# Four attention steps of a transformer layer in another order: weighted sum behind the scores, both query or key units behind that

## The diff under test

In steps 2 to 5 TensorE runs the weighted sum right behind the scores, then both units, then the transposes. VectorE takes both row maxima first, then the bias additions of two units, the second unit of a step being taken in the next step (that of step 5 in step 5). `late_bank` gets a further condition.

```diff
+        W_FIRST = range(2, len(AT))          # len(AT) is 6
...
         def late_bank(k):
+            if any(k == LATE_AT[step, 0] for step in W_FIRST):
+                return bank[E_BANKS[1]]
             return bank[6 if k in (1, 3) else LATE_QK_BANK]
...
# VectorE
+                if step in W_FIRST:
+                    row_max(step, 1)
+                    if step - 1 in W_FIRST:
+                        late_qk(late_unit(step - 1, 1))
+                    late_qk(late_unit(step, 0))
+                    inverse_sums(step, 0)
+                    low_oT(step - 2)
+                    if step + 1 not in W_FIRST:
+                        late_qk(late_unit(step, 1))
+                    copy_eT(step - 1)
+                    inverse_sums(step, 1)
+                    continue
...
# TensorE
                 scores(step)
...
+                if step in W_FIRST:
+                    weigh_v(step - 2)
+                    project_qk(late_unit(step, 0))
+                    project_qk(late_unit(step, 1))
+                    transpose_e(step - 1, (0,))
+                    pe.wait_ge(qk1_ready, late_unit(step, 0) - EARLY + 1)
+                    transpose_e(step - 1, (1,))
+                    continue
```

## The computation

```python
Q = (x @ Wq + bq).reshape(B, N, 16, 64).transpose(0, 2, 1, 3)   # K, V alike
scores = jnp.einsum('bhid,bhjd->bhij', Q, K)
attn = jax.nn.softmax(columns, axis=-1)      # columns: scores, all 37 tokens lie in the band
out = (attn @ V).transpose(0, 2, 1, 3).reshape(B, N, 1024) @ Wo + bo
...
h = h + ffn(layernorm(h))                    # top 2 of 8 experts, capacity, gelu
```

## The kernel as it stood

| what | value |
|---|---|
| time, median of 3 runs | 182.3 us (182.11 to 182.59) |
| time of the profiled execution | 182.38 us |
| its span, first to last instruction | 180.5 us |
| PE (TensorE matmuls) busy | 173.5 us, 96% |
| DVE (VectorE) busy | 119.6 us, 66% |
| ACT (ScalarE) busy | 109.9 us, 61% |
| POOL (GpSimd) busy | 86.4 us, 48% |
| PE's share of the chain that ended last | 82% |

### Its profile

How to read it: one execution, slowest core, us unless ns; L and a number is a source line. 1 busy time by engine, 2 the same in 40 slices (tenths; PEclk the granted TensorE clock), 3 DMA queues, 4 the chain that set the end, 5 groups by cost and what they waited for, 6 DMA issues and landing times.

```text
span 180.5 us, 4155 instructions
## 1 busy us (share of the span) xinstructions
PE 173.5 (96%) x1525; PEld 158.1 (88%) x1525; DVE 119.6 (66%) x282; ACT 109.9 (61%) x379; POOL 86.4 (48%) x81
## 2 busy tenths in 40 slices
PE   7999999999999999999999999999999999999990
PEld 2799887899988888888899999979899999999980
DVE  0855684791267777789947779889757556656540
ACT  3165795356587756668958342765947666765720
POOL 1048869796032444445461034305506577198833
PEclk9999999999999999999999999999999999999999
DMA  5999946757600000029410049999019899412122
GB/s 166 377 408 409 373 125 186 180 131 255 212 4 0 0 4 0 5 22 353 150 84 36 0 95 359 306 390 357 30 25 371 239 355 366 113 22 25 22 22 22
DMA packets 17601, 29.78 MB, mean 165 GB/s; under 512 B 1730, under 2 KB 13186, under 8 KB 17489
## 3 DMA queue, kind: packets, MB, share of 16 engines
q1 hardware_dynamic: 16270, 27.82, 46.1%
q0 software_dynamic: 896, 0.79, 3.6%
q10 hardware_dynamic: 416, 0.92, 1.5%
HBM read 25.70 MB, written 1.39 MB: 150 GB/s over the span
## 4 chain that ended last, share of the span: by engine, by line
PE 82%; ACT 6%; DVE 5%; issue 2%; DMA 2%; POOLq 1%; POOL 1%; DVEq 0%; ACTq 0%
PE bank L1341 15%; PE bank L1084 12%; PE bank L1358 11%; PE bank L1185 8%; PE bank L1056 8%; ACT e_sb L535 6%; PE bank L1224 4%; PE bank L1165 4%; PE bank L1148 3%; PE bank L1000 3%; PE bank L1091 2%; PE bank L1136 2%; DMA out<-y_sb,row_at 2%; PE bank L1037 1%; DVE neg_max L732 1%
## 5 line engine op out<-in xcount | busy, mean ns | idle before, releaser
L535 ACT ACTIVATE e_sb<-bank,neg_max 111x111 f32<-111x111 f32 (+1 forms) x96 | 31.7, 360 | 12.5 <-DVE neg_max L732 12.5
L388 POOL TENSOR_TENSOR e_sb<-e_sb,row_inv 111x444 f32<-111x444 f32 (+1 forms) x24 | 20.1, 844 | 34.9 <-DVE row_inv L751 34.9
L1341 PE MATMUL bank<-xe_sb,w 128*128 128x93 f32 x256 | 29.8, 275 | 0.1
L1341 PEld LDWEIGHTS bank<-xe_sb,w 128*128 128x128 f32 x256 | 29.2, 192 | 0.5 <-issue 0.4
L420 POOL TENSOR_TENSOR w_lo<-w,w_hi 128x1024 fp32r<-128x1024 f32 x8 | 21.6, 2702 | 9.5 <-DVE gate_parts L924 5.9
L430 POOL DMA_INDIRECT out<-y_sb,row_at x8 | 12.9, 1610 | 19.5 <-DVE y_sb L985 10.9
L598 ACT ACTIVATE w_hi<-w 128x1024 fp32r<-128x1024 f32 x16 | 16.1, 1052 | 9.9 <-PE bank L1358 9.9
L535 ACT ACTIVATION_READ_ACCUMULATOR e_sb<-bank,neg_max 111x1 f32 (+1 forms) x96 | 21.4, 223 | 0.0
L1084 PE MATMUL bank<-lnT_hi,w_hi 128*128 128x296 f32 x64 | 20.7, 324 | 0.2 <-DVE kT_sb L765 0.2
L640 ACT ACTIVATE bank<-bank,b_sb 128x93 f32<-128x93 f32 x64 | 15.9, 315 | 7.3 <-PE bank L1341 7.3
L1084 PE MATMUL bank<-lnT_hi,wqk_lo 128*128 128x296 f32 x64 | 19.1, 299 | 0.0
(11 more groups left out here) (153 smaller groups left out, 435.8 us busy)
## 6 DMA issues: line engine op xcount, KB each, us to landing
w<-w SPq DMA_DIRECT2D x16, 1024.0 KB, 7.4
patches_sb<-patches SPq DMA_DIRECT2D x3, 384.0 KB, 6.4
w_raw<-wv SPq DMA_DIRECT2D x1, 1024.0 KB, 9.2
w_raw<-wq SPq DMA_DIRECT2D x1, 1024.0 KB, 12.0
w_raw<-wk SPq DMA_DIRECT2D x1, 1024.0 KB, 15.1
wo_sb<-wo SPq DMA_DIRECT2D x1, 1024.0 KB, 17.4
wT_sb<-wT ACTq DMA_DIRECT2D x2, 384.0 KB, 4.9
patches_sb<-patches SPq DMA_DIRECT2D x4, 192.0 KB, 5.4
```

The lines of the kernel that those rows point to most:

```text
L388: pool.tensor_tensor(e, e, row_inv[0:n, g % 2, b, :].unsqueeze(2).to_broadcast([n, 4, n]), ALU.mult).then_inc(norm_ready, 1)
L535: act.activation(e_sb[0:n, g % 2, b, j, 0:n], score_bank(g, b)[0:n, j * W3:j * W3 + n], ACT.Exp, bias=neg_max[0:n, g % 2, b, j:j + 1], acc ...
L1341: last = mm(bank[UP_BANKS[i]][:, k * CAP:(k + 1) * CAP], w1_sb[e][:, c, hc * 128:(hc + 1) * 128], xe_sb[:, c, e, :], start=c == 0, stop=c ...
```

## Timing with the edit

Slower: a run takes 3.1% more time than it did.

| what | before | after |
|---|---|---|
| time, median of 4 runs each | 182.44 us (182.11 to 182.81) | 188.08 us (187.84 to 188.26) |
| ratio to before, 95% interval | 1 | 1.0308 (1.0285 to 1.033) |
| span of the profiled execution | 180.5 us | 186.2 us |

The change costs 5.6 us. One run of all those told here, of the second experiment, lay 1.6% above its fellows (188.54 us) at a lower granted clock (0.982 of full speed, theirs 0.995 to 0.998), and no comparison uses it.

The account below looks back on a forecast made before the run. TensorE was taken to bound these steps; steps 3 to 5 losing about 1.55 us each and step 2 about 0.5 made 5.1 us together, little of it coming back. Forecast 187.3 us, range 185.8 to 188.5.

Parts of the forecast that it names:

- The bank is never used, and each unit waits for the one before: Steps 2 to 5: all eight units stay in bank 7, each waiting for VectorE's read; together 5.1 us lost.
- The second unit's wait: Steps 2 to 5, between the two units: TensorE stands 0.78 us a step until VectorE has read the first.
- The first unit's wait in steps 3 to 5: Before the first unit: VectorE's read behind both row maxima takes about 1.75 us, weighted sum covers 0.92, about 0.85 left.
- Steps 3 to 5 lose 1.55 us each: Attention steps 3 to 5: 0.78 + 0.85 - 0.08, about 1.55 us lost in each.
- Step 2 loses about 0.5 us: Attention step 2: 0.78 - 0.21 - 0.08, about 0.5 us lost.
- The new order saves at most 0.2 us a step in switches: TensorE, steps 2 to 5: units side by side save 0.08 us, at most 0.2 a step with the second switch.
- Little comes back later: After these steps: TensorE is 96% busy, so little of the 5.1 us comes back and the loss reaches the end.
- The other side: Steps 2 to 5: first unit gets its own bank, waits covered, only switches count; 181.6 us, no chance of its own given.

Follow-up runs that it names:

- the second experiment: Against the changed kernel, VectorE reads each step's second unit in that same step, all units still in bank 7; 185.63 us, ratio 1.0193 to the kernel before.

## Looking back

### Why the time came out so

The main cause is one PSUM bank (TensorE writes a unit into it, VectorE reads it out) for eight projection units, each a piece of the queries or keys, 128 rows x 296 tokens. The change was to put the two query or key units of a step side by side, one of them in another bank, but the condition that picks that bank compares numbers 0 to 14 with 21, 23, 25 and 27 and never holds. So each unit waits until VectorE has read the one before, and the work that used to lie between two units (the weighted sum, or transposes and scores) no longer covers the read. The time went from 182.44 to 188.08 us, +3.1%. With the condition mended and the order left as changed, the kernel took 182.0 us beside 182.14 before: the order costs nothing on balance, the shared bank all of it.

Point by point:

- **The bank is never used, and each unit waits for the one before.** Held. With one bank TensorE stood 2.5 us in front of second units and 2.3 in front of first ones; with two banks no such wait is left. The page Perfetto Trace Analysis of the Trainium skill, section Matmuls, says: "Independent matmul groups should rotate through different PSUM banks so the ACT/DVE evacuation of one overlaps the next group's matmuls". The trace agrees: a read of 0.52 us by VectorE left 0.62 us of standing TensorE with one bank, and none with two.
- **The second unit's wait, forecast as 0.78 us in four steps, 0.70 net of the saved switch.** The wait is there, and the net came out: with this wait alone a step took 5.52 us and not 4.83, so 0.69 more. But two terms were too small, and that they cancel is luck: against two banks the wait cost 0.88 us (TensorE stands for 0.62; without a wait the unit's first matmul also starts 0.16 us before the one ahead has ended, and is 0.10 shorter), and the new order saved 0.19 us, where the forecast's sum put 0.08.
- **The first unit's wait in steps 3 to 5, forecast as 0.85 us because VectorE reads the unit of the step before only behind two row maxima.** Held: with the read moved to the unit's own step, a step took 0.82 us less; from the end of the scores to the unit it was 1.74 us (60.39 to 62.13), forecast as about 1.75.
- **Steps 3 to 5 lose 1.55 us each.** Measured: 1.51, that is 0.88 + 0.82 - 0.19.
- **Step 2 loses about 0.5 us.** This is the term that failed: step 2 lost 1.43. It was priced by the units' bank alone, and the weighted sum's own wait was put at nothing. The weighted sum writes to bank 6, where the last unit of step 1 had been put, and waits until VectorE has read that. VectorE reads it behind the inverse of the row sums, which waits 1.16 us for ScalarE's exponentials. Before the change a unit of step 2 stood in between and took that time; with the weighted sum right behind the scores TensorE waited 1.09 us. With step 2 left in the old order it took 4.92 us again; in the new order with two banks, where no unit waits, it still took 0.53 us more than before. The line for this wait was in the code (`qk1_ready` in `weigh_v` for group 0) and the order of VectorE with it. (The 0.86 us that was read from step 2 of the kernel before as the same path holds more than the path: VectorE was at a row maximum from 55.23 to 55.84 and began the bias addition at 55.76. Only the 0.21 us of standing TensorE went into the sum.)
- **The new order saves at most 0.2 us a step in switches.** Held in steps 3 to 5: with two banks steps 3 to 5 took 4.64 us, 0.19 less than before. In all four steps it saved nothing, as step 2, with its 1.09 us wait, gave back 0.53.
- **Little comes back later.** Held: 5.71 us at the start of step 6, 5.7 at the end of the span.
- **The other side, a bank of its own for the first unit, 181.6 us.** Its condition, made true, gave 182.0 us, within the spread of the kernel before; what it lacks of the saving is again step 2.

So the forecast of 187.3 us lay 0.8 us below the measured time. In the steps, 5.97 us were lost where 5.1 were forecast, and that is step 2, mis-sized by 0.9 us; steps 3 to 5 together lost 0.1 less than forecast.

### What to carry to other kernels

When two pieces of work that hand a PSUM bank to another engine are moved side by side, the piece that stood between them was the cover of the read: look for a second bank, and make sure by the index that it is really taken. Before pulling a piece forward, list every wait in front of it, those of its first use among them (step 2 here), and follow each to the engine that signals it, with what that engine does first. A read put off to the next step comes behind that step's first work: moving one read by VectorE back into its own step was worth 0.82 us in each of three steps.

### What the runs showed of the hardware

In steps 3 to 5, with VectorE free when the first unit ended, the turn from one unit to the next through the same bank took 0.88 us more than with two banks, though the read itself lasts 0.52: VectorE started about 0.2 us behind the point where the next matmul could have followed, TensorE 0.05 us behind the read's end, and the first matmul behind the wait was longer, 0.41 us where it took 0.31 without one. (It was as long, 0.40 us, without a wait in front of the first unit, behind the weighted sum's 111-column matmuls.) The granted clock didn't fall in these steps: waits of 0.6 to 1.1 us, eight of them between 52 and 79 us of the changed kernel, left it at 1.00 of full speed, the upper of its two levels (2.4 GHz), in the stretch from 50 to 95 us.
